# A fused recurrent layer and ternary feed-forward layer on eight cores: the row tiles between the two matmul layers in a ring of five quarters, rounded in place and transposed as 16-bit halves

## The chip, the cores and the metric

One Trainium2 chip runs one program on all 8 of its cores, with no communication between them: core c computes 1024 of the 2048 rows of sequence c // 2. The metric is device time in microseconds (us) of the slowest core.

## The reference

`x` is 4 x 2048 x 2048 in float32. It is layer-normalized to `xn`, which feeds a recurrent layer and a feed-forward layer; their product is added to `x`. Cut to what matters (`_L0_attn_ref` and `_L0_ffn_ref`):

```python
ssm = xn @ Wx                                  # 128 B, 128 C, 32 delta columns
gate = sigmoid(xn @ Wg + bg)                   # 2048 x 2048
delta = softplus(delta_bias[..., None] + B_ssm[..., None, :])
h_t = exp(delta_t * A) * h_{t-1} + delta_t**2  # 32 heads x 128 states
y = einsum('blhn,bln->blh', hs, C_ssm)
s = ((y[..., None] + xg * Dp).reshape(b, l, dm) * gate) @ Wo

def bit_linear(x, w, b, dim_in):
    x_q = activation_quant(simple_rms_norm(x, dim_in))   # round to -127..127, by row
    w_q = sign(w) * mean(abs(w))
    return einsum('bsd,od->bso', x_q, w_q) + b
h = gelu(bit_linear(xn, w1, b1, 2048), exact)  # w1: 8192 x 2048
g = silu(bit_linear(h, w2, b2, 8192))          # w2: 2048 x 8192
out = x + s * g
```

The quantization of `h` needs the root mean square and the largest magnitude of a whole row of 8192 values before any of them can be rounded.

## The kernel before

The program is written by hand engine by engine, each wait and semaphore included; the order of the calls is the order on the engine. TensorE is PE, VectorE DVE, ScalarE ACT, GpSimd POOL, and SP only issues DMAs. It has these stages.

1. Quantization and layer 1. For the core's 8 row tiles (128 rows) DVE computes the row factors, subtracts the mean into `vq`, scales and adds `MAGIC`, which rounds to an integer in float32 (L808), and subtracts `MAGIC` into the bfloat16 tile `k1b` (L814). PE transposes `k1b` and ACT copies it out to `k1T`. Layer 1 is 128 groups of 16 matmuls (L1057, weights `k1T`, moving data the signs of w1); each result goes to DRAM scratch `S1`. The projection with `Wx`, the scan over time and its sums run between these groups.
2. The gate: 16 chunks. PE multiplies `Wg` and `xn` (32 matmuls, L1142) and spreads `y` (L1153). ACT applies Sigmoid in PSUM (L664), DVE forms `sf` (L967) and multiplies into `yfB` (L971).
3. The output projection with `Wo`: 32 groups of 32 matmuls (`wo_group`, L1208) over 8 pieces of `Wo`. ACT copies each from PSUM to `sev` (L625), SP stores it to `ssc`.
4. The row tiles between the layers: the 8 tiles t of 128 rows x 8192. A tile lies in `row` (32 KB per partition) as four quarters c. Each quarter comes back from `S1` by an SP load (L407), which waits until the quarter before it in the same place has been rounded away. `z_step` (DVE, L908) applies scale and bias, `gelu` (ACT, L630), `largest` (DVE, L913), `square` with a row sum (ACT, L641); `row_factors` is six tiny DVE steps and a power on POOL (L1344); `rounding` scales and adds `MAGIC` (DVE, L940; from tile 4 on ACT, L692, for quarters 1 and 3) and subtracts it into small bfloat16 tiles `k2c` (two of 1024 columns per quarter, L949). `turn_rows` transposes each eighth with 8 PE transposes (L1166; the data are loaded as weights, the identity moves) into banks 4 and 5, and `evict_k2` (ACT, L651) copies it to `k2T[t]`, the weights of layer 2. On DVE a tile's steps stand in the order z z z z, largest x4, factors, rounding x4; tiles 0 and 1 and part of 2 are placed between the gate's chunks by the tables `ROW_DVE` and `ROW_ACT`, `wo_ahead` and `wo_between` place projection groups ahead of and between a tile's transposes.
5. Layer 2: 64 pieces of w2, each signed by ACT to fp8 (L718) and summed by DVE (L988), times 8 row tiles: 512 groups of 4 matmuls (`group2`, L1223). The groups of pieces 0 and 1 for tiles 0 to 5 stand between the transposes of tile 7. 16 of the pieces are signed early, kept in DRAM and read back for the last quarter. Silu, times s, plus x and the stores follow, most of it under the last groups.

SP's queue is in order too: the stores of `sev` (`wo_stores`) stand behind all four row loads of a tile, and the w2 loads behind all of them.

## Time and profile before

| | |
|---|---|
| three runs | 1472.44, 1472.86, 1517.82 us, median 1472.86 |
| the profiled execution | 1469.62 us, of which 1467.9 us is the span of the slowest core |
| spans of the eight cores | 1457.7 to 1467.9 us |
| mean granted TensorE clock | 0.962 to 0.965 |
| busy share of the span | PE 88%, DVE 65%, ACT 59%, POOL 4% |
| gate stage | 658 to 792 us |
| projection and row tiles 2 to 7 | 792 to 1024 us |
| layer 2 without a break | 1024 to 1461 us |

Busy shares are means over stages with different limits. The stage of the change is read by its stretches, by the order in time on each engine, and by what ended each idle stretch; "[7.60 <-DVE k2c L949]" at the end of a row means that the engine stood idle for 7.60 us before it, until that work of DVE was done. PEclk is the granted TensorE clock, 1.00 being 2.4 GHz.

### The profile page before, as it was taken

Reading aid. Unit: us, or ns where it says so; the run is one execution under the profiler, and the core shown is the slowest. Engines: PE = TensorE matmul, PEld = TensorE weight load, DVE = VectorE, ACT = ScalarE, POOL = GpSimd, SP = SyncE. Lnnn points to the kernel's source line nnn. Section 1 sums busy time; section 2 is a strip of 40 time slices with the busy share of each in tenths; the row PEclk is TensorE's granted clock in tenths of the full one; section 3 lists DMA queues with packets and bytes.
Section 4 is the critical chain, followed back from the end, with each engine's and each line's share of the span. In section 5 each row is a group of like instructions: output and inputs, shape, how many; then the busy total and the mean of one; then the engine's idle time right before and its main releaser. Section 6 shows DMA issues by size and latency. Waiting matters only on the chain.

```text
span 1467.9 us, 20281 instructions; the slowest of 8 cores (1457.7 to 1467.9 us)
## 1 busy us (share of the span) xinstructions
PE 1292.2 (88%) x6980; PEld 636.4 (43%) x6980; DVE 948.3 (65%) x886; ACT 859.0 (59%) x796; POOL 61.8 (4%) x102
## 2 busy tenths in 40 slices
PE   2789898899999999999899997614999999999997
PEld 1344444444333333334345886512444444444443
DVE  6861345326999999984889864687554444442454
ACT  4643577626888988864776757788444334332111
POOL 1110001000000000000000000000001001000000
PEclk9999999999999999999999999756999999999999
DMA  9977999934455445359766586633977667654996
GB/s 295 338 227 185 331 317 326 316 121 154 152 172 171 148 154 173 113 153 251 155 129 176 180 223 159 201 146 108 321 271 257 241 217 230 237 200 157 264 296 222
DMA packets 81780, 311.55 MB, mean 212 GB/s; under 512 B 9616, under 2 KB 17808, under 8 KB 55312
## 3 DMA queue, kind: packets, MB, share of 16 engines
q1 hardware_dynamic: 51760, 230.71, 47.8%
q0 software_dynamic: 8320, 41.69, 12.5%
q10 hardware_dynamic: 21600, 37.87, 6.9%
q8 instruction: 57, 0.93, 0.3%
q14 instruction: 43, 0.35, 0.1%
HBM read 269.60 MB, written 58.72 MB: 224 GB/s over the span
## 4 chain that ended last, share of the span: by engine, by line
PE 53%; DMA 12%; issue 12%; ACT 10%; DVE 10%; ACTq 1%; POOL 0%; DVEq 0%; SPq 0%; POOLq 0%
PE pm L1223 30%; PE pm L1057 10%; DMA w1f<-w1blk 6%; PE pm L1142 5%; DVE d L856 3%; PE pm L1105 2%; PE pm L1208 2%; DMA S1sc<-ev 2%; ACT absj L496 2%; PE pm L1166 2%; DVE sl L746 2%; DMA row<-S1sc 2%; DVE d L874 1%; DMA ssc<-sev 1%; ACT a L598 1%
## 5 line engine op out<-in xcount | busy, mean ns | idle before, releaser
L1057 PE MATMUL pm<-sl,k1T 128*128 128x512 bf16 x2048 | 466.8, 384 | 22.0 <-ACT k1T L548 22.0
L1223 PE MATMUL pm<-sg,k2T 128*128 128x512 fp8e4 x2048 | 444.9, 380 | 2.2 <-DMA sg<-sgsc 2.2
L1057 PEld LDWEIGHTS pm<-sl,k1T 128*128 128x128 bf16 x2048 | 195.8, 99 | 283.5 <-issue 68.3
L1223 PEld LDWEIGHTS pm<-sg,k2T 128*128 128x128 bf16 x2048 | 200.6, 98 | 244.4 <-issue 5.8
L988 DVE TENSOR_REDUCE aw<-w2f 128x1 f32<-128x2048 f32 x64 | 145.8, 2285 | 128.0 <-DMA w2f<-w2blk 127.8
L718 ACT ACTIVATE sg<-w2f 128x2048 fp8e4<-128x2048 f32 x46 | 87.9, 1910 | 165.0 <-PE pm L1223 154.7
L1142 PE MATMUL pm<-xnT_ow,WgB 128*128 128x512 bf16 x512 | 115.5, 383 | 3.3 <-DVE yfB L971 3.3
L1208 PE MATMUL pm<-WoB,yfB 128*128 128x256 bf16 x1024 | 114.4, 274 | 3.2 <-DVE yfB L971 3.1
L1166 PE MATMUL pm<-eyeb_t,k2c 128*128 128x128 bf16 x512 | 41.7, 242 | 77.7 <-DVE k2c L949 68.4
L1208 PEld LDWEIGHTS pm<-WoB,yfB 128*128 128x128 bf16 x1024 | 100.1, 98 | 15.5 <-issue 3.7
L496 ACT ACTIVATE absj<-w1f 128x2048 int8<-128x2048 f32 x48 | 91.1, 1898 | 11.9 <-DMA w1f<-w1blk 5.5
L651 ACT ACTIVATE k2T<-pm 128x1024 bf16<-128x1024 bf16 x64 | 61.9, 1022 | 41.2 <-PE pm L1166 41.2
L908 DVE SCALAR_TENSOR_TENSOR row<-row,a1col,b1B_t 128x2048 f32<-128x2048 f32 x32 | 74.6, 2348 | 16.5 <-DMA row<-S1sc 16.0
L754 DVE TENSOR_SCALAR ev<-pm 128x512 f32<-128x512 f32 x64 | 43.8, 685 | 62.0 <-PE pm L1057 52.2
L746 DVE TENSOR_SCALAR sl<-w1f 128x2048 bf16<-128x2048 f32 x48 | 58.1, 1210 | 32.9 <-DMA w1f<-w1blk 30.0
L598 ACT ACTIVATE a<-d,At_t 128x1024 f32<-128x1024 f32 x64 | 73.5, 1149 | 9.5 <-ACT d L594 0.4
L856 DVE TENSOR_TENSOR d<-eB,pm 128x1024 f32<-128x1024 f32 x64 | 77.5, 1210 | 2.4 <-PE pm L1117 2.3
L594 ACT ACTIVATE d<-d 128x1024 f32<-128x1024 f32 x64 | 67.1, 1049 | 18.1 <-ACT ev L515 14.1
L1142 PEld LDWEIGHTS pm<-xnT_ow,WgB 128*128 128x128 bf16 x512 | 49.3, 99 | 63.4 <-issue 8.6
L864 DVE TENSOR_TENSOR_SCAN d<-a,d,d 128x1024 f32<-128x1024 f32 x32 | 75.1, 2347 | 1.4 <-ACT d L600 1.1
L864 DVE TENSOR_TENSOR_SCAN d<-a,d 128x1024 f32<-128x1024 f32 x32 | 73.1, 2286 | 1.5 <-ACT d L600 1.2
L732 ACT ACTIVATE zb<-zb 128x512 f32<-128x512 f32 x32 | 20.1, 630 | 91.8 <-DVE zb L1031 91.8
(112 smaller groups left out, 1205.1 us busy)
## 6 DMA issues: line engine op xcount, KB each, us to landing
w1f<-w1blk SPq DMA_DIRECT2D x80, 1024.0 KB, 8.7
w2f<-w2blk SPq DMA_DIRECT2D x64, 1024.0 KB, 6.7
S1sc<-ev ACTq DMA_DIRECT2D x128, 256.0 KB, 3.6
row<-S1sc SPq DMA_DIRECT2D x32, 1024.0 KB, 7.4
xt<-x_sh POOLq DMA_DIRECT2D x8, 1024.0 KB, 10.5
WgB<-Wg POOLq DMA_DIRECT2D x16, 512.0 KB, 6.5
WoB<-Wo POOLq DMA_DIRECT2D x8, 1024.0 KB, 13.1
ssc<-sev SPq DMA_DIRECT2D x32, 256.0 KB, 2.5
```

The costliest lines, as they stand in the source:

```text
L496: e.activation(out=absj[:], in_=w1f[i % 3][:], func=AF.Abs, accum_out=aw1[:, q:q + 1]).then_inc(abs1, 1)
L598: e.activation(out=a[:], in_=d[:], func=AF.Exp, scale=At[:, h:h + 1]).then_inc(ex_done, 1)
L718: e.activation(out=sg2[q % 4][:], in_=w2f[i % 3][:], func=AF.Sign, saturate=False).then_inc(sgn2, 1)
L746: e.tensor_scalar(out=sl_of(ib)[:, (q % 4) * 2048:(q % 4 + 1) * 2048], in0=w1f[i % 3][:], scalar1=TINY, scalar2=-TINY, op0=ALU.min, op1=AL ...
L856: e.tensor_mul(d_t[r % 6][:], eB[:, half * TOWN:(half + 1) * TOWN], pm[:, 2048:3072]).then_inc(dm_done, 1)
L864: e.tensor_tensor_scan(out=d[:], data0=a_t[r % 3][:], data1=d[:], initial=d_t[(r - 1) % 6][:, TOWN - 1:TOWN] if r % 2 else 0.0, op0=ALU.mu ...
L908: e.scalar_tensor_tensor(out=rc, in0=rc, scalar=a1col[:, t:t + 1], in1=b1B[:, c * 2048:(c + 1) * 2048], op0=ALU.mult, op1=ALU.add).then_in ...
L988: e.reduce_sum(out=aw1[:, 64 + q:65 + q], in_=w2f[i % 3][:], axis=AX.X, apply_absolute_value=True).then_inc(abs2, 1)
L1057: m = e.matmul(bank(n % 4), k1T[:, k * TOWN + t * 128:k * TOWN + (t + 1) * 128], sl_of(ib)[:, k * 512:(k + 1) * 512], start=(k == 0), stop ...
L1142: m = e.matmul(gate_banks(c)[:, tc * 512:(tc + 1) * 512], WgB[wg_place(c)][:, k * 128:(k + 1) * 128], xnT_ow[:, k * TOWN + tc * 512:k * TO ...
L1208: m = e.matmul(wo_bank(u)[:, h * 256:(h + 1) * 256], yfB[:, k * TOWN + t * 128:k * TOWN + (t + 1) * 128], wo_place(p)[:, k * 256:(k + 1) * ...
L1223: m = e.matmul(bank2(t), k2T[t][:, ic * 128:(ic + 1) * 128], sg2[q % 4][:, c * 512:(c + 1) * 512], start=(ic == 0), stop=(ic == 63))
```

## The change

- `MAGIC` becomes 12582912 + 16384. The low 16 bits of the float32 word are then the integer k + 16384. The separate subtraction (`k1b`, `k2c`) is gone: PE transposes every other 16-bit half of the float32 tile (`low_halves`, a step of two bfloat16 elements), and the eviction reads PSUM as int16 and subtracts 16384 (`bias=-LOW`). In stage 1 `vq` becomes two buffers, which PE reads directly.
- `row` becomes a ring of five quarters (40 KB). Quarter n = 4t + c lies in place n % 5 and its load waits for the transposes of quarter n - 5. DVE's order per tile becomes: evictions 6 and 7 of the tile before, z1, z2, largest 0 or 1, z3, largest, z0 of the next tile, factors, four roundings, largest 0 of the next tile. DVE does all four roundings of every tile. Evictions 6 and 7 of each tile go to DVE, 0 to 5 stay on ACT.
- The projection groups between transposes are halves of 16 matmuls; 12 whole groups stand ahead of tile 5. ACT issues the stores of `sev`, each behind the next eviction; `sev` has two buffers.
- Four pieces of w2 are loaded (into `w2f[2]`), signed and summed between the steps of tiles 6 and 7, and their groups for tiles 0 to 5 stand between the transposes of tiles 5, 6 and 7.
- The gate is (tanh((v + bg) / 2) + 1) / 2: ACT does Tanh, DVE multiplies by (value + 1), and the eviction to `sev` halves.

The core of the diff:

```diff
-MAGIC = 12582912.0
+LOW = 16384.0
+MAGIC = 12582912.0 + LOW
-    ROW_DVE = [0, 1, 2, 4, 7, 10] + [2 * c for c in range(6, 16)]
-    ROW_ACT = [0, 1, 2, 3, 6, 8, 10, 14, 18, 20, 22, 24, 24, 28, 32, 36]
+    ROW_DVE = [0, 1, 5, 7, 10, 13, 16, 17, 20, 22, 25, 28, 31, 32, 35, 37]
+    ROW_ACT = [0, 1, 2, 4, 8, 9, 13, 15, 17, 19, 22, 23, 27, 29, 31, 33]
...
-        return {2: range(0, 5), 3: range(7, 14), 4: range(16, 23), 5: range(25, 32)}.get(t, range(0))
+        return {2: range(0, 3), 3: range(5, 10), 4: range(12, 17), 5: range(19, 31)}[t]
...
+    SIGN_AT = {78: 0, 89: 1, 98: 2, 103: 3}
+    ABS_AT = {93: 0, 97: 1, 108: 2, 112: 3}
...
-        row = sb("row", 102 * KB, INNER, F32)
-        k2c = [sb(f"k2c{i}", (134 + 2 * i) * KB, 1024, BF16) for i in range(4)]
+        row = sb("row", 102 * KB, 5 * 2048, F32)
+        row_low = row.bitcast(BF16)
...
+        def low_halves(words, k):
+            return words[:, k * 256:(k + 1) * 256:2]
+        def row_piece(t, c):
+            at = (4 * t + c) % 5
+            return row[:, at * 2048:(at + 1) * 2048]
+        def w2_place(i):
+            return w2f[2] if i < 4 else w2f[(i - 4) % 3]
+        def w2_before(i):
+            return i - 1 if i < 4 else i - 3 if i >= 6 else None
...
+            def row_load(n):
+                if n == 4:
+                    e.wait_ge(py_done, 32)
+                elif n >= 5:
+                    e.wait_ge(tp_done, 2 * (n - 5) + 2)
+                if n == 24:
+                    e.wait_ge(sq2_done, 24)
+                t, c = n // 4, n % 4
+                e.dma_start(out=row_piece(t, c), in_=S1_hbm[t][:, c * 2048:(c + 1) * 2048]).then_inc(row_in[n % 5], 16)
+            def w2_load(i):
+                if i == 0:
+                    e.wait_ge(wo_done, 28)
+                elif w2_before(i) is None:
+                    e.wait_ge(z_done, 32)
+                else:
+                    e.wait_ge(sgn2, SIGNS2[w2_before(i)])
+                    e.wait_ge(abs2, w2_before(i) + 1)
+                    if KEPT2[w2_before(i)]:
+                        e.wait_ge(sgk_set, KEPT2[w2_before(i)])
+                e.dma_start(out=w2_place(i)[:], in_=w2_hbm[ORDER2[i]]).then_inc(w2_in[i % 3], 16)
...
             def wo_evict(u):
                 e.wait_ge(wo_done, u + 1)
-                if u >= 3:
-                    e.wait_ge(s_out[u % 3], 16 * (u // 3))
-                e.activation(out=sev[u % 3][:], in_=wo_bank(u), func=AF.Copy).then_inc(sev_done, 1)
+                if u >= 2:
+                    e.wait_ge(s_out[u % 2], 16 * (u // 2))
+                e.activation(out=sev[u % 2][:], in_=wo_bank(u), func=AF.Copy, scale=0.5).then_inc(sev_done, 1)
+                if u >= 1:
+                    wo_store(u - 1)
...
-                e.activation(out=k2T[t][:, p * 1024:(p + 1) * 1024], in_=bank_bf(4 + n % 2), func=AF.Copy).then_inc(tev_done, 1)
+                e.activation(out=k2T[t][:, p * 1024:(p + 1) * 1024], in_=bank_int(4 + n % 2), func=AF.Copy,
+                             bias=-LOW).then_inc(tev_a, 1)
...
-                e.activation(out=gate_banks(c), in_=gate_banks(c), func=AF.Sigmoid, bias=bgc[:, c:c + 1]).then_inc(gt_done, 1)
+                e.activation(out=gate_banks(c), in_=gate_banks(c), func=AF.Tanh, scale=0.5,
+                             bias=bgh[:, c:c + 1]).then_inc(gt_done, 1)
...
             def rounding(t, c):
...
-                    e.tensor_scalar(out=k2c_place(n)[:], in0=row[:, (2 * c + p) * 1024:(2 * c + p + 1) * 1024],
-                                    scalar1=MAGIC, scalar2=None, op0=ALU.subtract).then_inc(q2_done, 1)
+                e.wait_ge(sq2_done, 4 * t + 4)
+                e.tensor_scalar(out=row_piece(t, c), in0=row_piece(t, c), scalar1=hs[:, 13:14], scalar2=MAGIC, op0=ALU.mult,
+                                op1=ALU.add).then_inc(q2_done, 1)
+
+            def evict_k2(t, p):
...
+                e.tensor_scalar(out=k2T[t][:, p * 1024:(p + 1) * 1024], in0=bank_int(4 + n % 2), scalar1=-LOW, scalar2=None,
+                                op0=ALU.add).then_inc(tev_d, 1)
...
-                e.tensor_mul(yfB[:, c * TOWN:(c + 1) * TOWN], sf[:], gate_banks(c)).then_inc(yf_done, 1)
+                e.scalar_tensor_tensor(out=yfB[:, c * TOWN:(c + 1) * TOWN], in0=gate_banks(c), scalar=1.0, in1=sf[:],
+                                       op0=ALU.add, op1=ALU.mult).then_inc(yf_done, 1)
...
             def turn_rows(t, j):
...
-                        m = e.transpose(bank_bf(4 + n % 2)[:, k * 128:(k + 1) * 128], k2c_place(n)[:, k * 128:(k + 1) * 128],
-                                        eyeb[:])
+                        m = e.transpose(bank_bf(4 + n % 2)[:, k * 128:(k + 1) * 128],
+                                        low_halves(row_low[:, at:at + 4096], 8 * (n % 2) + k), eyeb[:])
```

On PE, the end of tile 4's transposes to the end of tile 5's. `WoB` rows are projection matmuls (32 to a group), `eyeb_t` rows transposes, `sg` rows layer 2. Before:

```order
L1166 MATMUL pm<-eyeb_t,k2c_120 128x128 x8
L1166 MATMUL pm<-eyeb_t,k2c_118 128x128 x8
L1208 MATMUL pm<-WoB_128,yfB 128x256 x96
L1208 MATMUL pm<-WoB_129,yfB 128x256 x128
L1166 MATMUL pm<-eyeb_t,k2c_119 128x128 x8
L1166 MATMUL pm<-eyeb_t,k2c_120 128x128 x8
L1166 MATMUL pm<-eyeb_t,k2c_118 128x128 x8
```

and in the changed kernel:

```order
L1210 MATMUL pm<-eyeb_t,row 128x128 x16
L1250 MATMUL pm<-WoB_129,yfB 128x256 x48
L1250 MATMUL pm<-WoB_130,yfB 128x256 x128
L1250 MATMUL pm<-WoB_129,yfB 128x256 x128
L1250 MATMUL pm<-WoB_130,yfB 128x256 x96
L1210 MATMUL pm<-eyeb_t,row 128x128 x16
L1250 MATMUL pm<-WoB_130,yfB 128x256 x32
L1210 MATMUL pm<-eyeb_t,row 128x128 x16
L1271 MATMUL pm<-sg_0_142,k2T_131 128x512 x4
L1271 MATMUL pm<-sg_0_142,k2T_132 128x512 x4
L1210 MATMUL pm<-eyeb_t,row 128x128 x16
```

Seven whole groups stood ahead of tile 5's transposes and nothing between them; now twelve stand ahead, the last one behind the first pair of transposes, and layer 2 begins between the others.

On DVE, from tile 5's last rounding through tile 6's factors (L913/L946 are the maxima, L908/L941 the scale and bias, L985 the sums of w2, L980 the new evictions). Before:

```order
L949 TENSOR_SCALAR k2c_119<-row 128x1024
L949 TENSOR_SCALAR k2c_120<-row 128x1024
L949 TENSOR_SCALAR k2c_118<-row 128x1024
L908 SCALAR_TENSOR_TENSOR row<-row,a1col,b1B_t 128x2048 x4
L913 TENSOR_REDUCE hs<-row 128x1 x4
L919 TENSOR_REDUCE hs<-hs 128x1
L921 TENSOR_REDUCE hs<-hs 128x1
```

and in the changed kernel:

```order
L970 TENSOR_SCALAR row<-row,hs 128x2048 x4
L946 TENSOR_REDUCE hs<-row 128x1
L980 TENSOR_SCALAR k2T_136<-pm 128x1024 x2
L985 TENSOR_REDUCE aw_52<-w2f_141 128x1
L941 SCALAR_TENSOR_TENSOR row<-row,a1col,b1B_t 128x2048 x2
L946 TENSOR_REDUCE hs<-row 128x1
L941 SCALAR_TENSOR_TENSOR row<-row,a1col,b1B_t 128x2048
L985 TENSOR_REDUCE aw_52<-w2f_141 128x1
L946 TENSOR_REDUCE hs<-row 128x1 x2
L941 SCALAR_TENSOR_TENSOR row<-row,a1col,b1B_t 128x2048
L952 TENSOR_REDUCE hs<-hs 128x1
```

The four scale-and-bias steps and the four maxima no longer stand in blocks; the evictions of the tile before and two sums of w2 stand among them, and the next tile's first step stands ahead of the factors.

On ACT, around tile 5's evictions (L703 transposed eighths, L671 projection, L663 its store, L737 signs of w2, L679 Gelu), the changed kernel:

```order
L671 ACTIVATE sev_125<-pm 128x512
L663 DMA ssc<-sev_126 128x2x256
L671 ACTIVATE sev_126<-pm 128x512
L663 DMA ssc<-sev_125 128x2x256
L663 DMA ssc<-sev_126 128x2x256
L737 ACTIVATE sg_0_142<-w2f_141 128x2048
L703 ACTIVATE k2T_136<-pm 128x1024 x6
L694 ACTIVATE sqj_123,hs<-row 128x2048
```

The last projection eviction, both last stores and the first sign stand ahead of tile 5's evictions; before, the signs of pieces 0 and 1 stood in tile 7.

## Rows read from the trace of the kernel before

**Rows 1.** Stretches of the slowest core: us, busy (x) per engine, PEclk, DMA share, GB/s.

```profile
658.00:792.00 134.00, 126.82 (x676) 58.09 (x674) 101.28 (x88) 78.92 (x69) 8.40 (x15) 0.99 0.74 181
...
893.00:941.00 48.00, 37.21 (x352) 32.81 (x352) 27.41 (x27) 31.68 (x32) 1.58 (x3) 0.89 0.70 186
941.00:976.00 35.00, 7.31 (x64) 6.03 (x64) 26.86 (x24) 28.11 (x24) 0.54 (x1) 0.55 0.46 151
```

**Rows 2.** Waits of PE: who for whom, us in total, times, longest.

```profile
PE pm L1166 <- DVE k2c L949: 68.4, 7, 24.0
```

**Rows 3.** PE in order of time, gate stage: start us, us, work, xcount [idle before].

```profile
736.32 1.07 PE L1166 MATMUL pm<-eyeb_t,k2c 128*128 128x128 bf16 x16
737.22 7.07 PE L1142 MATMUL pm<-xnT_ow,WgB 128*128 128x512 bf16 x32
...
744.55 7.08 PE L1142 MATMUL pm<-xnT_ow,WgB 128*128 128x512 bf16 x32
...
795.31 17.63 PE L1208 MATMUL pm<-WoB,yfB 128*128 128x256 bf16 x160 [3.11 <-DVE yfB L971]
```

**Rows 4.** PE in order of time, from tile 5 to layer 2.

```profile
909.69 24.86 PE L1208 MATMUL pm<-WoB,yfB 128*128 128x256 bf16 x224
943.52 1.86 PE L1166 MATMUL pm<-eyeb_t,k2c 128*128 128x128 bf16 x16 [8.96 <-DVE k2c L949]
...
1011.61 4.66 PE L1223 MATMUL pm<-sg,k2T 128*128 128x512 fp8e4 x12
...
1016.99 2.75 PE L1223 MATMUL pm<-sg,k2T 128*128 128x512 fp8e4 x12
```

**Rows 5.** The chain that ended last, its longest pieces: start us, us, work.

```profile
19.72 15.12 DMA w1f<-w1blk
...
1024.12 323.75 PE pm L1223 x1500
...
1433.04 27.87 PE pm L1223 x128
```

**Rows 6.** DVE in order of time, tile 7.

```profile
985.30 9.77 DVE L908 SCALAR_TENSOR_TENSOR row<-row,a1col,b1B_t 128x2048 f32<-128x2048 f32 x4
994.99 8.86 DVE L913 TENSOR_REDUCE hs<-row 128x1 f32<-128x2048 f32 x4
...
1005.36 0.16 DVE L921 TENSOR_REDUCE hs<-hs 128x1 f32<-128x4 f32 x1 [1.25 <-ACT sqd L641]
...
1007.54 1.29 DVE L940 TENSOR_SCALAR row<-row,hs 128x2048 f32<-128x2048 f32 x1
```

**Rows 7.** DVE groups: forms, xcount, busy us, mean ns, idle before.

```profile
L949 DVE TENSOR_SCALAR k2c<-row 128x1024 bf16<-128x1024 f32 x64 | 42.2, 692 | 17.9 <-PE pm L1166 13.6 <-DVE row L940 4.0
...
L971 DVE TENSOR_TENSOR yfB<-sf,pm 128x1024 bf16<-128x1024 f32 x16 | 19.5, 1222 | 13.8 <-ACT pm L664 12.2 <-DVE sf L967 1.6
...
L761 DVE COPY xnT_ow<-pm 128x1024 bf16<-128x1024 bf16 x8 | 5.5, 692 | 16.4 <-PE pm L1067 16.4
```

**Rows 8.** ACT groups, same columns.

```profile
L651 ACT ACTIVATE k2T<-pm 128x1024 bf16<-128x1024 bf16 x64 | 61.9, 1022 | 41.2 <-PE pm L1166 41.2
L630 ACT ACTIVATE row<-row 128x2048 f32<-128x2048 f32 x32 | 60.6, 1910 | 3.3 <-DVE row L908 3.2
L641 ACT ACTIVATE sqd<-row 128x2048 bf16<-128x2048 f32 x24 | 45.8, 1910 | 1.9 <-ACT sqd L641 0.4
...
L625 ACT ACTIVATE sev<-pm 128x512 f32<-128x512 f32 x32 | 18.4, 596 | 19.8 <-DMA ssc<-sev 19.8
...
L664 ACT ACT_TABLE_LOAD x7 | 9.0, 1283 | 7.7 <-PE pm L1142 7.6
```

**Rows 9.** DMA of the row loads from issue to landing.

```profile
DMA to landing us min/median/max: 4.8/7.4/21.8
```

**Rows 10.** DVE waiting for a row load, tile 5.

```profile
915.63 2.35 DVE L908 SCALAR_TENSOR_TENSOR row<-row,a1col,b1B_t 128x2048 f32<-128x2048 f32 x1 [6.12 <-DMA row<-S1sc]
```

**Rows 11.** Weight loads of 4-byte elements on PE.

```profile
L1191 PEld LDWEIGHTS pm<-alphas,onesf 128*128 128x128 f32 x2 | 0.3, 188 | 0.2 <-issue 0.2
```

404 lines of the change are left out of this document (212 added, 192 removed).

## The prediction

> **What bounds the kernel now.** I first cut the slowest core's span into stretches [rows 1]. In the gate stage PE is busy 126.8 of 134 us; from 941 to 976 us it is busy 7.3 of 35, and its granted clock there is 0.55, the lower level of 1.2 GHz. The waits name the cause [rows 2]: transposes waiting 68.4 us for the rounded tiles of DVE. PE in order of time shows where [rows 4]: the last projection group ends at 909.69 + 24.86 = 934.6 us, and tiles 5, 6 and 7 follow one after another with little for PE to do. The chain of waits [rows 5] runs from 1024.1 us almost wholly through PE in layer 2: 1500 matmuls in 323.75 us, 0.2158 us each, 0.863 us per group of four. By 1024.1 us 9 of the 512 groups are done; 503 take 434.2 us, and PE ends at 1433.04 + 27.87 = 1460.9, so 2.6 us of waits lie in it, and 7.0 us of tail follow. At the start the chain goes through loads of w1 [rows 5], not through DVE.
>
> So the time is: when the transposes of tile 7 end, plus the groups then left. The sum follows PE to that point.
>
> **What costs nothing.** In stage 1 one DVE step of about 1.2 us per tile goes. The chain there is held by w1 loads and ACT, so I give it 0, at most 3 us of gain. The gate's factor of a half and the (value + 1) change no instruction count; the DVE multiply takes what it took (the L971 row, [rows 7]). Layer 2 keeps its loads and signs, and more pieces are ready at its start; 0.
>
> **The transposes.** Sixteen take 0.90 us: at 736.32 they start and the gate's matmuls follow at 737.22 [rows 3]. The weights are now read with a step of two elements. The trace has no such load. Below, 56 ns per transpose as now; above, the load of 4-byte weights, 188 ns [rows 11], which would be 3.0 us for sixteen. I take the lower, being the same number of 2-byte elements.
>
> **The new DVE evictions** read 1024 int16 values from PSUM. The nearest rows are the copy of 1024 bfloat16 values from PSUM, 692 ns, and a 1024-column operation on float32 in PSUM, 1222 ns [rows 7]. I take 0.7, the width being 16 bit. Here a rule speaks against the row: the Trainium skill (VectorE: DVE Perf Modes, Mode 2×_2P) says that a one-source operation gets both read ports only with its data in SBUF. What the row shows is explained by its Mode 2×_1P, 16-bit packing, which would hold for the eviction; if the other rule alone held, each would take 1.2 us, about 1 us per tile and 4 us in the sum.
>
> **The gate stage.** A chunk takes 744.55 - 737.22 = 7.33 us, sixteen 117.3, the eight pairs of transposes in it 7.2: 124.5. Before, 7.2 us of idle and a start at low clock made it 134. In the new order two first roundings (tiles 0 and 1) stand behind a maximum, the next tile's first step and the factors; by the DVE durations each comes 3 us after PE gets there. 130.7 us: the gate's matmuls end at 788.9, the projection starts at 792.4 instead of 795.3 [rows 3]. With Tanh the table loads between gate and Gelu (14 of 1.283 us, seven in front of each, one group in [rows 8]) may go; I take them as gone.
>
> **One row tile, steady.** DVE steps, back to back: scale and bias 9.77 / 4 = 2.4 with a wait in it, 2.3 without; maximum 8.86 / 4 = 2.2; factors from 1003.85 (end of the maxima) to 1007.54 less the 1.25 waited = 2.4; a rounding 1.3 [rows 6]. ACT: Gelu 1.8 to 1.9, square with read-out 2.1, eviction 1.0, projection eviction 0.6 [rows 8]. Put z1 at 0: z1, z2 to 4.5; maximum 1 to 6.7; z3 to 9.0; maximum 2 to 11.2. ACT's string square, Gelu, square, Gelu, square, Gelu with two projection evictions releases maximum 3 at 13.2; it ends at 15.4, z0 of the next tile at 17.7, factors at 20.1, roundings at 25, maximum 0 at 27.3. PE starts transposing at 21.4 and, with a half projection group (1.75 us) behind each 0.9, ends at 30.2; DVE's two evictions wait for it, to 31.5. **Period 31.5 us**, of which 3 is the new wait for evictions 6 and 7; everything on DVE queues behind it. Before, a tile took 35 (941 to 976, [rows 1]) with nothing for PE.
>
> **Projection and tiles 2 to 4.** A group is 3.5 us (17.63 / 5, [rows 3]). Tile 2's first rounding starts at 808.5 by the same steps, tile 3's at 840, tile 4's at 871.5. PE: three groups to 803, wait to 809.8, tile 2 with four halves 10.6 to 820.4; five groups to 837.9, wait to 841.3, to 851.9; five groups to 869.4, wait to 872.8, to 883.4; twelve less one groups and the first pair of tile 5, then the last: **929.8** instead of 934.6. Tile 5's roundings (903) are long done; PE, not DVE, binds here.
>
> **The last three tiles.** The last projection eviction, two stores, a sign and an eviction stand on ACT ahead of what PE's second pair needs (0.6 + 0.8 + 1.9 + 1.0 = 4.3; the two store issues lie between nothing and one small eviction each, and I take 0.8); the rest of tile 5 with six groups 6.6: 940.7. DVE: two evictions 0.9, then z, maxima and factors 18.1, a wait of 0.5 for Gelu behind the sign, and two sums of w2 priced as maxima, 4.5: rounding of tile 6 at 964.7. Transposes and three groups, begun at the low clock (twelve matmuls took 4.66 at it and 2.75 later [rows 4]), to 973.8. Tile 7 likewise, without a next tile: evictions 0.9, 20.8 to the rounding at 995.5, 1.3, and 12 us of transposes with six groups, at first at the low clock: **1008.8**. By then 24 groups are done. These two tiles stay bound by DVE and ACT: 68 us, in which PE has 20 us of groups and transposes.
>
> **The sum.** 488 groups x 0.863 = 421.2: 1430.0. Waits 2.6, tail 7.0: span 1439.6. The profiled execution was 1.7 over its span: 1441.3, against 1469.6, so 28 less. Row loads: quarter n now leaves only when quarter n - 5 has been transposed, so z1 waits for a load issued at 22.3 of the cycle, 9.2 us ahead; the median is 7.4 [rows 9]. For loads slower than that I add 1: 1442. The median of the runs shown is 3 above the profiled execution, and I forecast such a median: **1445 us**. Where the 28 comes from: 4.8 from the projection's end, and the rest from tiles 5 to 7: before 89.5 us (934.6 to 1024.1) less 9 groups inside, 81.7; now 79.0 less 24 groups, 58.3; so 23.4. What is late next is PE in layer 2 alone.
>
> **The rivals.**
> - *The rows run more smoothly than my string* (chance 0.25). ACT's evictions and DVE's overlap better, no wait of PE in front of tiles 2 to 4 (7 + 3.4 + 3.4 us), clock kept up (5 us). For: DVE is busy only 77% in the old tiles [rows 1], so the order matters more than the load. Against: each of those waits comes out of a dependence. 1445 - 19 = 1426.
> - *The small prices go the other way* (0.13): table loads stay and delay the gate as before (3.5 us), evictions at 1.2 us (4). 1452. The Trainium skill (ScalarE: Activation LUTs, Table sets) lists tanh with exp and with sigmoid, and gelu as the anchor of another set; by that list the loads would stay. The rows show only that Sigmoid and Gelu do not share one.
> - *The ring is too short: slower* (0.08). The row loads of tile 5 before were so late that DVE stood 6.12 us for one [rows 10]; the slowest took 21.8 us [rows 9]. Each us over 9.2 delays z1, and that counts in tiles 3, 4, 6 and 7: 4 us of total per us. It eats the whole gain from 16.2 us on; at 17 us the time is 1445 + 31 = 1476. The projection's weights load in the same stretches, as then. Against: then four row loads came at once, now one per 2.7 us.
> - *The strided weights are slow: slower* (0.05): +2.1 us for sixteen, 8.4 per tile on the same four tiles and tile 5: +42, 1487. If only partly so, the gain goes at 100 ns more per transpose.
> - *The early groups do nothing* (in the forecast's own range): if sign or load of a piece is late, PE waits inside tiles 6 and 7, where it has 48 us to spare; only more than that would show.
>
> **How the numbers follow.** My forecast has 0.49 and its own range is 1435 to 1456. Over all cases the range 1422 to 1480 leaves out 2 in 10: a smoother run below, a slow load or weight above. Two per cent, about what a measurement can tell here, is below 1443.4 or above 1502.3. Below lie the first rival and two fifths of the forecast: 0.45. Above lie ends of the last two: 0.05. Within: 0.50.
>
> **What the changed profile would show.** PE's transposes at 0.9 us for sixteen in the dense stretch; a DVE eviction of 0.7 us; no table load between gate chunks; the projection's start near 792 and its end near 930; PE waits in front of tile 5 gone and two long ones, in front of tiles 6 and 7, left; 1009 for the end of tile 7. Wrong if: PE waits for the evictions of ACT, DVE for row loads by more than 2 us per tile, or ACT stands for the landing of a store in front of evictions; each moves the end of tile 7.

## The result, and the profile after

The changed kernel took **1498.76 us** in the median (1492.44, 1496.56, 1500.95, 1509.24), the kernel before 1476.14 us beside it (1472.44 to 1517.82, four runs). The ratio is **1.0169**, 95% interval 1.0087 to 1.025: slower, and since the interval reaches past 1.02, whether by more than 2% stays unclear. The forecast was 1445 with a range to 1480. Times given here and below are medians of all executions, ratios leave out those in which a die ran at a lower clock, and of the run e8_before_act_stores below that leaves two of five, too few for an interval. The profiled execution took 1492.44 us; the page's head and its first rows:

```profile
span 1490.9 us, 20096 instructions; the slowest of 8 cores (1473.0 to 1490.9 us)
## 1 busy us (share of the span) xinstructions
PE 1306.9 (88%) x6980; PEld 640.6 (43%) x6980; DVE 914.9 (61%) x839; ACT 813.0 (55%) x759; POOL 61.4 (4%) x101
```

DVE and ACT are less busy than before (948.3 and 859.0 us), as the diff says, and the span is longer. So the time went into waits. All of what follows is core 6, the slowest. First the waits of ACT between 790 and 1060 us, then those of PE from 800 us on; the columns are who waits for what, us in total, times, longest.

```profile
ACT sev L671 <- DMA ssc<-sev: 44.5, 18, 6.4
ACT row L679 <- DVE row L941: 35.2, 11, 13.2
ACT k2T L703 <- PE pm L1210: 25.9, 13, 5.4
```

```profile
PE pm L1210 <- DVE row L970: 38.3, 5, 16.9
PE pm L1210 <- ACT k2T L703: 22.2, 5, 14.3
PE pm L1271 <- ACT sg L737: 14.5, 2, 13.3
```

The answer to [rows 2] is that the 68.4 us of PE behind DVE's rounding shrank to 38.3 (45.3 with the gate stage) and came back as 22.2 behind ACT's evictions and 14.5 behind a sign. And ACT stands for something that the changed code put there: 44.5 us for the landing of the projection's stores, where the kernel before had 19.8 [rows 8].

The chain of waits between 790 and 1060 us says how much of this is on the path (shares by line; then start us, us, what):

```profile
by line: DMA ssc<-sev 34.2%; issue 15.4%; DVE row L941 8.6%; PE pm L1271 6.3%; PE pm L1210 6.0%; ACT row L679 5.1%; DMA row<-S1sc 4.1%; DVE hs L946 3.7%; DVE row L970 2.4%; ACT k2T L703 2.2%; ACT sg L737 1.3%; DVE aw L985 1.2%; DVE k2T L980
...
821.63 11.76 DMA ssc<-sev
...
876.00 9.08 DMA ssc<-sev
...
932.38 11.04 DMA row<-S1sc
```

A third of the chain, some 92 of 270 us, is a 256 KB store under way. The chain counts each store from its issue; for 44.5 us of it ACT stood idle. ACT in order of time (start us, us, engine, line, operation, idle before) shows the mechanism at its densest; ACTq is ACT's own DMA issue:

```profile
951.71 0.60 ACT L671 ACTIVATE sev<-pm 128x512 f32<-128x512 f32 x1 [3.37 <-DMA ssc<-sev]
951.78 0.37 ACTq L663 DMA_DIRECT2D ssc<-sev  x1
954.00 0.60 ACT L671 ACTIVATE sev<-pm 128x512 f32<-128x512 f32 x1 [1.69 <-DMA ssc<-sev]
954.07 0.37 ACTq L663 DMA_DIRECT2D ssc<-sev  x1
956.29 0.60 ACT L671 ACTIVATE sev<-pm 128x512 f32<-128x512 f32 x1 [1.69 <-DMA ssc<-sev]
...
967.09 0.60 ACT L671 ACTIVATE sev<-pm 128x512 f32<-128x512 f32 x1 [5.58 <-DMA ssc<-sev]
...
974.20 0.60 ACT L671 ACTIVATE sev<-pm 128x512 f32<-128x512 f32 x1 [1.68 <-DMA ssc<-sev]
```

Two buffers, and each store issued behind the next eviction: when eviction u is due, the store of u-2 has only just been issued, behind eviction u-1. So most of these evictions of 0.60 us come 2.3 us apart (two took 3.9 and 6.2), and ten of them, from the one at 947.77, take 26.4 us. What is queued behind them on ACT gets late, and PE with it:

```profile
948.49 3.65 PE L1250 MATMUL pm<-WoB,yfB 128*128 128x256 bf16 x32 [3.12 <-ACT sev L671]
...
960.33 3.66 PE L1250 MATMUL pm<-WoB,yfB 128*128 128x256 bf16 x32
978.30 1.93 PE L1210 MATMUL pm<-eyeb_t,row 128*128 128x128 bf16 x16 [14.31 <-ACT k2T L703]
...
1001.48 4.54 PE L1271 MATMUL pm<-sg,k2T 128*128 128x512 fp8e4 x12 [13.33 <-ACT sg L737]
1011.55 1.86 PE L1210 MATMUL pm<-eyeb_t,row 128*128 128x128 bf16 x16 [5.53 <-DVE row L970]
...
1043.79 1.86 PE L1210 MATMUL pm<-eyeb_t,row 128*128 128x128 bf16 x16 [16.85 <-DVE row L970]
```

The last projection group ended at 964.0 us, not at 929.8, the first roundings of tiles 2, 3 and 4 came at 817.9, 858.6 and 898.9 (forecast 808.5, 840, 871.5), and tile 7's transposes ended at 1055.3, not at 1008.8.

The ten evictions began late for another reason too. DVE and ACT just before them:

```profile
943.51 2.35 DVE L941 SCALAR_TENSOR_TENSOR row<-row,a1col,b1B_t 128x2048 f32<-128x2048 f32 x1 [10.97 <-DMA row<-S1sc]
945.95 1.91 ACT L679 ACTIVATE row<-row 128x2048 f32<-128x2048 f32 x1 [13.18 <-DVE row L941]
```

The load of tile 6's first quarter waits in `row_load` for the last square of tile 5 (`if n == 24`), left at 932.38 us, 0.4 us behind the issue of a 1 MB piece of `Wo`, and landed 11.04 us later. DVE's step stood for it, the Gelu for that step, and the evictions behind the Gelu in ACT's queue.

The theory to be tested, **A**: the landings in ACT's queue cost the gain. Rivals: **B**, the row loads come too late for a ring of five (the 11.0 us just shown); **C**, the early pieces of w2 come in the wrong order (13.33 us for the second sign). And one smaller question: this core's gate stage began at 662.4 us, 4.2 later than the slowest core's before. Does the new first stage cost that?

### The profile page after: what moved, and what is told of

Same layout as the page of the kernel before. It is cut to its first block, busy times and chain, and to the rows that moved or that the text cites. A ratio compares the mean times of both kernels' runs of the same rounds, so it can differ in the third digit from the quotient of the medians.

```text
span 1490.9 us, 20096 instructions; the slowest of 8 cores (1473.0 to 1490.9 us)
## 1 busy us (share of the span) xinstructions
PE 1306.9 (88%) x6980; PEld 640.6 (43%) x6980; DVE 914.9 (61%) x839; ACT 813.0 (55%) x759; POOL 61.4 (4%) x101
## 4 chain that ended last, share of the span: by engine, by line
PE 53%; DMA 14%; DVE 13%; issue 11%; ACT 8%; ACTq 1%; DVEq 0%; POOL 0%; SPq 0%; POOLq 0%
PE pm L1271 29%; PE pm L1100 13%; DMA ssc<-sev 6%; PE pm L1185 4%; DMA w1f<-w1blk 4%; DVE d L887 3%; DVE row L941 2%; PE pm L1148 2%; DMA S1sc<-ev 2%; PE pm L1210 2%; DVE sl L782 2%; ACT absj L534 1%; DVE d L905 1%; ACT row L679 1%; ACT a L637 1%
## 5 line engine op out<-in xcount | busy, mean ns | idle before, releaser
L1271 PE MATMUL pm<-sg,k2T 128*128 128x512 fp8e4 x2048 | 451.3, 383 | 19.1 <-ACT sg L737 14.5
L985 DVE TENSOR_REDUCE aw<-w2f 128x1 f32<-128x2048 f32 x64 | 145.7, 2284 | 121.6 <-DMA w2f<-w2blk 121.6
L757 ACT ACTIVATE sg<-w2f 128x2048 fp8e4<-128x2048 f32 x44 | 84.0, 1909 | 159.9 <-PE pm L1271 147.6
L1250 PE MATMUL pm<-WoB,yfB 128*128 128x256 bf16 x1024 | 121.4, 282 | 7.0 <-DVE yfB L1015 3.5
L1210 PE MATMUL pm<-eyeb_t,row 128*128 128x128 bf16 x512 | 40.9, 242 | 67.5 <-DVE row L970 45.3
L679 ACT ACTIVATE row<-row 128x2048 f32<-128x2048 f32 x32 | 61.0, 1907 | 56.0 <-DVE row L941 56.0
L946 DVE TENSOR_REDUCE hs<-row 128x1 f32<-128x2048 f32 x32 | 72.7, 2280 | 18.1 <-ACT row L679 18.1
L941 DVE SCALAR_TENSOR_TENSOR row<-row,a1col,b1B_t 128x2048 f32<-128x2048 f32 x32 | 74.6, 2343 | 11.0 <-DMA row<-S1sc 11.0
```

The lines of the kernel that those rows point to most:

```text
L757: e.activation(out=sg2[q % 4][:], in_=w2_place(i)[:], func=AF.Sign, saturate=False).then_inc(sgn2, 1)
L941: e.scalar_tensor_tensor(out=row_piece(t, c), in0=row_piece(t, c), scalar=a1col[:, t:t + 1], in1=b1B[:, c * 2048:(c + 1) * 2048], op0=ALU. ...
L985: e.reduce_sum(out=aw1[:, 64 + ORDER2[i]:65 + ORDER2[i]], in_=w2_place(i)[:], axis=AX.X, apply_absolute_value=True).then_inc(abs2, 1)
L1250: m = e.matmul(wo_bank(u)[:, h * 256:(h + 1) * 256], yfB[:, k * TOWN + t * 128:k * TOWN + (t + 1) * 128], wo_place(p)[:, k * 256:(k + 1) * ...
L1271: m = e.matmul(bank2(t), k2T[t][:, ic * 128:(ic + 1) * 128], sg2[q % 4][:, c * 512:(c + 1) * 512], start=(ic == 0), stop=(ic == 63))
```

## The experiments

One table first, since all verdicts are read from it. A single core is a poor witness here: in one execution the eight cores enter the gate stage up to 16 us apart. So the stages are taken from all cores: for each event the median over the eight, in the profiled execution, and the differences of those (us). "Gate" is from its first matmul to the projection's first, "rows" from there to the last transpose of tile 7, "layer 2" from there to the start of the last group's last matmul. The ratio is to the kernel before, with its interval.

| kernel | gate begins | gate | rows | layer 2 | ratio |
|---|---|---|---|---|---|
| before | 655.4 | 135.8 | 228.7 | 437.3 | 1 |
| changed | 658.1 | 139.1 | 253.6 | 428.6 | 1.0169 (1.0087 to 1.025) |
| e1_no_stores | 655.9 | 138.9 | 222.4 | 426.2 | 0.9912 (0.9887 to 0.9938) |
| e2_own_store | 657.0 | 137.6 | 241.3 | 424.6 | 1.0004 (0.998 to 1.0028) |
| e3_four_bf16 | 659.6 | 137.6 | 223.6 | 424.4 | 0.9875 (0.9847 to 0.9903) |
| e4_stage1_before | 659.3 | 138.7 | 252.3 | 425.3 | 1.0126 (1.0094 to 1.0159) |
| e6_before_tanh | 655.8 | 129.6 | 226.1 | 436.0 | 0.9958 (0.9935 to 0.9981) |
| e7_no_early_pieces | 655.6 | 137.7 | 205.2 | 445.7 | 0.9936 (0.9907 to 0.9965) |
| e8_before_act_stores | 655.0 | 136.0 | 252.1 | 439.2 | see there |
| e9_sums_moved | 657.0 | 138.3 | 217.8 | 423.9 | 0.9866 (0.9839 to 0.9893) |
| e10_all_three | 659.0 | 133.5 | 218.6 | 426.6 | 0.9791 (0.9758 to 0.9823) |
| e11_stage1_in_best | 659.9 | 133.7 | 218.3 | 424.3 | 0.9807 (0.9781 to 0.9833) |
| e12_turns_later | 655.3 | 133.5 | 249.7 | 427.5 | 1.009 (1.0064 to 1.0116) |
| e13_two_bf16 | 659.9 | 139.8 | 242.3 | 425.0 | 1.0028 (1.0003 to 1.0052) |

**The stores left out of the changed kernel.**

```diff
-                if u >= 2:
-                    e.wait_ge(s_out[u % 2], 16 * (u // 2))
+                if u >= 2:
+                    e.wait_ge(sev_done, u - 1)
                 e.activation(out=sev[u % 2][:], in_=wo_bank(u), ...
-                if u >= 1:
-                    wo_store(u - 1)
```

> The changed kernel with the 32 stores of the projection's output left out (the last part reads pieces of x in place of s, of the same size), so ScalarE's evictions wait for no landing. Theory A (each eviction of the projection stands in ScalarE's queue for the landing of the store two before it, 68.9 us of such waits on core 6, 92 us of the chain between 790 and 1060): the projection ends near 930, not 964, the last transposes of tile 7 near 1010 to 1020, not 1055, and the time falls by 35 to 45 us, to 1452 to 1465 us. Rival B (the row loads come late, because five quarters are too few and the weight loads of the projection stand in their way; 10.97 us of it at 943.5): the time falls by at most 10 us and VectorE's waits for row loads take the place. Rival C (the early w2 pieces come in the wrong order on ScalarE, 13.3 us of waiting for sign 1 at 1001): the fall is 20 to 25 us and TensorE still stands over 10 us for a sign.

Measured: 1465.94 us, ratio 0.9912, 1 us above theory A's range. (The 68.9 us in the expectation, and the 69 in the next, are not what the trace shows: ACT's waits for landings are 44.5 us.) The rows stage falls from 253.6 to 222.4 us; these 31 us go with the stores, be it by the wait for them or by their traffic, which the runs below take apart in part. Row loads still hold DVE for 4.7 us, in place of 11.0, so rival B is at most a small part. PE still stands 13.3 us for the second sign: rival C's wait is there, and the gain came without touching it. That it costs nothing is argued, not shown: right behind it PE stands for DVE's rounding again (5.53 and 16.85 us in the changed kernel), and no run shortens the sign's wait alone.

**Each store behind its own eviction.**

```diff
-                if u >= 1:
-                    wo_store(u - 1)
-                if u == 31:
-                    wo_store(31)
+                wo_store(u)
```

> The changed kernel with each store of the projection issued right behind its own eviction, not behind the next one; still two buffers in ScalarE's queue. Theory A: each landing (2.1 to 6 us) starts one eviction earlier; in the run of ten evictions behind one another the spacing falls from 2.3 us to about 1.5, and where they stand apart (about 4 us) most of a landing is covered. The waits for landings fall from 69 us to about 30, the time by 15 to 25 us, to 1474 to 1484. Against it: the store now waits for its own eviction's end (0.6 us each, 20 us of ScalarE's time); if that decides, the time stays within 5 us of 1499. Rivals B and C: no change beyond 5 us.

Measured: 1480.67 us, ratio 1.0004, as theory A said. Waits for landings on the slowest core:

```profile
ACT sev L671 <- DMA ssc<-sev: 31.0, 10, 8.3
```

Over the eight cores they are 13.1 to 31.0 us, where the changed kernel has 44.5 to 54.4. A store issued one eviction earlier gives 12 us of the rows stage back, with as many buffers and as many bytes, though the landings got longer (median 5.0 us in place of 2.5). So it matters when the landing is waited for.

**Four bf16 buffers in the place of two fp32 ones.**

```diff
-        sev = [sb(f"sev{i}", (2 + 2 * i) * KB, 512, F32) for i in range(2)]
+        sev = [sb(f"sev{i}", (2 + i) * KB, 512, BF16) for i in range(4)]
...
-                if u >= 2:
-                    e.wait_ge(s_out[u % 2], 16 * (u // 2))
+                if u >= 4:
+                    e.wait_ge(s_out[u % 4], ...)     # the store of u - 4
```

> The changed kernel with the projection's output stored in bf16 and evicted into four buffers of 1 KB in the place of two of 2 KB; order and queues unchanged. Theory A: the landing of four before is over by the time the buffer comes round, waits for landings fall under 10 us, and the time comes within 6 us of the kernel without the stores: 1452 to 1468. If the stores cost by their traffic and not by the wait, it lies halfway. Rivals B and C: under 10 us of change.

Measured: 1459.87 us, ratio 0.9875, **faster than before** (by less than 2%, but the interval ends at 0.9903), and the full gain of leaving the stores out while storing everything. ACT's waits between 790 and 1060 us on its slowest core:

```profile
ACT row L679 <- DVE row L942: 32.6, 13, 8.5
ACT k2T L704 <- PE pm L1211: 24.1, 13, 5.3
ACT sev L671 <- PE pm L1251: 18.1, 10, 3.8
...
ACT sev L671 <- DMA ssc<-sev: 3.1, 1, 3.1
```

The evictions now wait for PE, not for the DMA. In order of time PE ends the projection and starts tile 5's second pair with 4.46 us of waiting where the changed kernel had 14.31; the forecast had 4.3:

```profile
949.48 1.93 PE L1211 MATMUL pm<-eyeb_t,row 128*128 128x128 bf16 x16 [4.46 <-ACT k2T L704]
...
973.69 5.05 PE L1272 MATMUL pm<-sg,k2T 128*128 128x512 fp8e4 x12 [13.33 <-ACT sg L738]
983.75 1.87 PE L1211 MATMUL pm<-eyeb_t,row 128*128 128x128 bf16 x16 [5.01 <-DVE row L971]
...
1016.35 1.86 PE L1211 MATMUL pm<-eyeb_t,row 128*128 128x128 bf16 x16 [16.82 <-DVE row L971]
```

These landings are not shorter (median from issue to landing 4.6 us against 2.5 in the changed kernel, perhaps as several now overlap); they are only not waited for.

**Half the bytes, the same waits**, to tell the traffic from the wait: bf16, but two buffers.

```diff
-        sev = [sb(f"sev{i}", (2 + 2 * i) * KB, 512, F32) for i in range(2)]
+        sev = [sb(f"sev{i}", (2 + 2 * i) * KB, 512, BF16) for i in range(2)]
```

> The changed kernel with the projection's output stored in bf16, but still in two buffers, each store one eviction late: half the bytes, the same waits. With four such buffers the ratio was 0.9875. Theory A (the wait for the landing costs, not the traffic): a landing of half the bytes is a little shorter, the waits on ScalarE stay over 40 us, and the ratio is 1.010 to 1.017. If the traffic costs: 1.000 or less.

Measured: 1482.00 us, ratio 1.0028: between the two expectations, and below the one of theory A. ACT still waits 38.9 us in 14 places on the slowest core, and the rows stage is 242.3 us. A landing now has a median of 2.0 us in place of 2.5, and the 38.9 us are just under the 40 that theory A asked for. So of the 30 us of the rows stage between the changed kernel and the one with four buffers, 11 go with the bytes at two buffers and 19 only with the buffers; by the ratios (1.0169, 1.0028, 0.9875) the bytes bring about half. Whether they do so by a shorter landing or by leaving room for the row and weight loads is not told apart, and no run has more buffers with the bytes unchanged. My expectation counted the waits and gave the bytes too little.

**The stores alone, put into the kernel before**: two buffers, stores in ACT's queue behind the next eviction, everything else as it was (diff as in the change's `wo_store` and `wo_evict`).

> The kernel before with one part of the change alone: the projection's output in two buffers, not three, each store issued from ScalarE's queue behind the next eviction, not from SyncE's. Theory A: the same waits arise in the old kernel, 40 us or more of landings on ScalarE, which stands ahead of Gelus, squares and k2T evictions; since the old kernel has some room there, 15 to 40 us slower (1.010 to 1.027). If the waits hurt only in the new order of the work (the tiles' halves, the ring), under 5 us (below 1.004).

Measured: 1498.04 and 1494.55 us, against 1469.65 to 1480.32 for the kernel before on that chip, so about 1.5% slower, as theory A said. The rows stage grows from 228.7 to 252.1 us, almost what the changed kernel has (253.6). Its waits of ACT:

```profile
ACT sev L625 <- DMA ssc<-sev: 47.2, 12, 13.6
```

The same few lines cost 23.4 us of the rows stage in the old order too, without ring, halves or early pieces. The edit takes the buffer away and moves the store at once, so the share of each is open here. With the runs above, theory A is shown from both sides.

**The first stage put back**, in the changed kernel and in the fastest version.

```diff
-                e.tensor_scalar(out=vq[L % 2][:], in0=vq[L % 2][:], scalar1=c_(18), scalar2=MAGIC, ...).then_inc(k1_done, 1)
+                e.tensor_scalar(out=vq[:], in0=vq[:], scalar1=c_(18), scalar2=MAGIC - LOW, ...).then_inc(st, 1)
...
+                e.tensor_scalar(out=k1b[L % 2][:], in0=vq[:], scalar1=MAGIC - LOW, scalar2=None,
+                                op0=ALU.subtract).then_inc(k1_done, 1)
```

> The changed kernel with only the first stage put back: one fp32 buffer for the scaled rows, a bf16 copy in two buffers, contiguous transposes and bf16 evictions. On core 6 the gate stage of the changed kernel began 4.2 us later than before (662.4 against 658.2). If the new first stage is the cause, the gate stage begins 3 to 4 us earlier and the time is 1494 to 1496 us; if not (the clock, or the records of one execution), the two stay within 1 us, near 1499.

> The fastest version so far (0.9791 of the kernel before) with the first stage put back as it was: one fp32 buffer, a bf16 copy, contiguous transposes, bf16 evictions. On the profiled core of the changed kernel the gate stage had begun 4.2 us late, but over all eight cores its start has a median of 658.1 us in the changed kernel, 659.3 with the first stage put back in it and 655.4 in the kernel before, from cores that lie 12 us apart. Theory: the first stage neither costs nor gives; the ratio is 0.977 to 0.982. Rival: the new first stage costs 3 to 4 us, and this version reaches 0.975 to 0.977.

Measured: 1495.90 us (1.0126), and 1450.07 us (0.9807, against 0.9791 with the new stage). The gate begins at 659.3 and 659.9 us in the median core with the old stage, at 655.3 to 659.9 in the nine kernels with the new one. The first of these times lies where the expectation had put it if the new first stage were the cause, but the gate stage did not begin earlier; the second lies in the range for no effect. The intervals overlap and neither sign repeats: the first stage is worth nothing that can be measured here, and the 4.2 us are within the spread of the cores.

**The tanh gate alone, in the kernel before.**

```diff
-                e.activation(out=gate_banks(c), in_=gate_banks(c), func=AF.Sigmoid, bias=bgc[:, c:c + 1])
+                e.activation(out=gate_banks(c), in_=gate_banks(c), func=AF.Tanh, scale=0.5, bias=bgh[:, c:c + 1])
```

> The kernel before with the tanh gate alone. Seven of the table loads of 1.28 us between the gate's chunks go (9 us of ScalarE in the gate stage), TensorE stood 3.3 us for yfB there. Theory: ScalarE has slack, the gate stage ends at most 2 us earlier: 0.998 to 1.001. If ScalarE bound the gate stage: 0.995 or less.

Measured: 1467.80 us, ratio 0.9958, and the gate is 129.6 us in place of 135.8. The ratio lies between my two expectations, and the 6.2 us of the stage are three times what I had allowed: the table loads on ACT did hold the gate stage. Of PE's 7.2 us of halts in it before (3.3 for `yfB`, 3.2 for `k2c`, 0.7 for `sf`) none is left, and one of 1.95 us for weights is new:

```profile
713.06 3.61 PE L1148 MATMUL pm<-xnT_ow,WgB 128*128 128x512 bf16 x16 [1.95 <-DMA WgB<-Wg]
```

This result raised a question that the changed profile had hidden: the change has the tanh gate too, and its gate takes 139.1 us. PE in order of time in the changed kernel:

```profile
717.48 1.05 PE L1210 MATMUL pm<-eyeb_t,row 128*128 128x128 bf16 x16 [3.42 <-DVE row L970]
718.41 5.29 PE L1185 MATMUL pm<-xnT_ow,WgB 128*128 128x512 bf16 x16
...
728.29 1.07 PE L1210 MATMUL pm<-eyeb_t,row 128*128 128x128 bf16 x16
729.20 3.62 PE L1185 MATMUL pm<-xnT_ow,WgB 128*128 128x512 bf16 x16
...
770.46 1.86 PE L1210 MATMUL pm<-eyeb_t,row 128*128 128x128 bf16 x16 [3.63 <-DVE row L970]
772.12 5.76 PE L1185 MATMUL pm<-xnT_ow,WgB 128*128 128x512 bf16 x16
```

The two halts are those of the forecast. But the sixteen matmuls behind each take 5.29 and 5.76 us where sixteen take 3.62 at full clock, and the second halt's transposes 1.86 in place of 1.06. In stretches (us, busy per engine, then granted clock):

```profile
660.00:700.00 40.00, 40.00 (x187) 16.91 (x186) 23.84 (x18) 14.70 (x13) 3.50 (x7) 1.00 0.90 244
700.00:740.00 40.00, 36.58 (x210) 17.43 (x209) 28.41 (x25) 21.41 (x19) 2.92 (x6) 0.96 0.96 216
740.00:780.00 40.00, 36.37 (x180) 16.71 (x179) 32.67 (x28) 21.16 (x20) 2.71 (x5) 0.91 0.49 95
```

A part of the second and third stretch thus ran at the lower level, 1.2 GHz, the rest at 2.4. The halts cost 7.05 us themselves and 1.67 + 0.80 + 2.14 = 4.6 us behind them. In the run with the tanh gate alone the same two stretches have 1.00, and the sixteen matmuls behind its halt of 1.95 us took 3.61.

**The eight turns of the gate stage half a chunk later**, where their roundings are done.

```diff
-    TURN_MID = {7: (0, 1), 8: (0, 3), 13: (1, 1), 14: (1, 3)}
-    TURN_END = {6: (0, 0), 7: (0, 2), 12: (1, 0), 13: (1, 2)}
+    TURN_MID = {7: (0, 0), 8: (0, 2), 13: (1, 0), 14: (1, 2)}
+    TURN_END = {7: (0, 1), 8: (0, 3), 13: (1, 1), 14: (1, 3)}
```

with two entries of `ROW_ACT` (13 to 11, 27 to 25) so that ACT's evictions follow.

> The changed kernel (1.0169 of the kernel before) with the eight turns of the gate stage half a chunk later and nothing else. Theory: the gate stage takes 129 to 132 us in place of 139 (median of the cores), but the stores' landings still set the projection stage, which began earlier only; of the 8 us some 5 to 8 reach the end: ratio 1.011 to 1.014. Rival: as the waits for landings absorb it, no gain (1.016 or more).

Measured: 1490.74 us, ratio 1.009 (1.0064 to 1.0116), a little below the range that theory gave; the rival falls. The gate is 133.5 us, a gain of 5.6, not of 7 to 10. The halts for DVE are gone; a wait of 4.5 us for a piece of the gate's weights (`WgB`), which the halt had covered, came up in the place of the first.

**The early pieces of w2 taken out of the version with four buffers**: no sign, sum or group of layer 2 before tile 7 is done.

> The version with four bf16 store buffers (0.9875 of the kernel before), without early w2 pieces: no group of the second layer, no sign and no sum before tile 7's last rounding; the first w2 piece is loaded early, the next two when b1 is done with. Theory: 24 groups at 0.863 us (20.7 us of TensorE) move behind tile 7, against which three to four sums of 2.28 us leave VectorE's chain and two signs of 1.9 us ScalarE's; the first signs then come 3 to 5 us late. Net 12 to 16 us slower: 0.995 to 0.999. Rival C (the early pieces cost on VectorE and ScalarE what they give to TensorE): 0.985 to 0.990.

Measured: 1462.24 us, ratio 0.9936, between the two expectations, against 0.9875 with them. So the early pieces help, by 9 us in the ratios, whose intervals just do not meet; in the two profiled executions rows and layer 2 together differ by 3 us, which is less than the spread of the cores. The expected 12 to 16 us were too many. Without them the rows stage is 18.4 us shorter (205.2 against 223.6) and layer 2 is 21.3 us longer. The 18.4 is more than the sums' 9.1 us on DVE, so most of what the 24 groups save at the end is paid before it.

**Three of the sums off that chain.** A sum of w2 (2.28 us) lies between DVE's row steps; two go where DVE stands anyway, one to the end.

```diff
-    SIGN_AT = {78: 0, 89: 1, 98: 2, 103: 3}
-    ABS_AT = {93: 0, 97: 1, 108: 2, 112: 3}
+    SIGN_AT = {78: 0, 89: 1, 101: 2, 105: 3}
+    ABS_AT = {91: 0, 106: 1, 112: 2, 120: 3}
```

> The version with four bf16 store buffers (0.9875 of the kernel before), with the sums of the four early w2 pieces moved on VectorE: the first into the 29 us in which VectorE stands ahead of tile 5's last evictions, the second into the 3.1 us ahead of tile 6's, the last behind tile 7's roundings; two signs and the loads 1 to 3 moved to suit. In that version tiles 6 and 7 run on VectorE's chain, and three of these sums (2.28 us each) lay on it. Theory: the chain is VectorE's, tile 7's first rounding comes 5 to 7 us earlier, and the ratio is 0.983 to 0.985. If ScalarE's Gelus and squares bound the two tiles instead, the gain is under 2 us (0.986 to 0.988). TensorE's wait of 13.3 us for the second sign stays about the same or moves to the wait for the rounding, since the sign does not bound.

Measured: 1453.69 us, ratio 0.9866 (0.9839 to 0.9893) against 0.9875 before it. That is not the 0.983 to 0.985 of the theory but what the rival said (0.986 to 0.988), though the interval holds both. In the profiled execution the rows stage is 5.8 us shorter; of the times alone nothing can be told. PE's long waits after the gate stage changed sides (for DVE's rounding 20.7 us in place of 29.4, for signs 20.3 in place of 14.5), their sum hardly.

**All three together**: four buffers, moved sums, later turns.

> The version with four bf16 store buffers and moved sums (0.9866 of the kernel before), with the eight turns in the gate stage half a chunk later, each pair where its rounding is done, and ScalarE's evictions of them moved to suit. In that version TensorE halts 3.43 and 3.63 us there for the roundings, and the half chunk behind each halt takes 4.80 and 5.28 us in place of 3.40, with a granted clock of 0.96 and 0.91 between 700 and 780 us; the kernel before with the tanh gate alone ran the same stage without a halt, at a clock of 1.00, from the gate's start to the projection's in 129.6 us (median of the cores) against 138.3 here. Theory: the halts and what the clock gives up after them go, the stage takes 129 to 132 us, and the ratio is 0.980 to 0.983. Rival: VectorE's chain of the first two tiles sets the stage, the wait moves to yfB or the evictions: over 136 us and a ratio of 0.985 or more.

Measured: 1448.35 us, ratio **0.9791** (0.9758 to 0.9823), the fastest of all, 2.1% below the kernel before (the interval reaches from 1.8 to 2.4%) and 3.7% below the change. The expectation was 0.980 to 0.983. PE around the first and the second turn of its slowest core:

```profile
717.36 4.92 PE L1187 MATMUL pm<-xnT_ow,WgB 128*128 128x512 bf16 x16 [4.75 <-DMA WgB<-Wg]
722.12 1.06 PE L1212 MATMUL pm<-eyeb_t,row 128*128 128x128 bf16 x16
...
769.80 1.05 PE L1212 MATMUL pm<-eyeb_t,row 128*128 128x128 bf16 x16
770.69 3.62 PE L1187 MATMUL pm<-xnT_ow,WgB 128*128 128x512 bf16 x16
```

The second halt is gone with its tail, the first has become the weight load. That load is what an engineer would move next; no run did.

## Why the prediction was wrong

It was wrong in direction: 1445 forecast, the chance of a slowdown over 2% put at 0.05, the measured time 18.8 us above the range.

- **The step that failed is the price of a projection eviction on ACT.** "One row tile, steady" puts two of them at 0.6 us each between square and Gelu, "The last three tiles" puts "the last projection eviction, two stores" at 0.6 + 0.8. I priced what each instruction does when it runs, and asked nowhere when the buffer that it writes comes free. The row with the answer was on hand: 19.8 us of landings at three buffers [rows 8]. The diff took one buffer away and issued each store one eviction later; both move the landing into the wait. Measured: 44.5 us of waits, and a rows stage of 253.6 us (median of the cores) in place of 216.4.
- **"PE, not DVE, binds here"**, for tiles 2 to 4, failed as a consequence: ACT held the tiles, through the landings. "One row tile, steady" forecast 31.5 us from one tile's roundings to the next one's. The roundings of tiles 3 and 4, in the changed kernel and then with four buffers:

```profile
858.64 4.88 DVE L970 TENSOR_SCALAR row<-row,hs 128x2048 f32<-128x2048 f32 x4 [0.18 <-DVE hs L964]
...
898.94 4.87 DVE L970 TENSOR_SCALAR row<-row,hs 128x2048 f32<-128x2048 f32 x4 [0.18 <-DVE hs L964]
```

```profile
852.29 4.87 DVE L971 TENSOR_SCALAR row<-row,hs 128x2048 f32<-128x2048 f32 x4 [0.18 <-DVE hs L965]
...
883.79 4.88 DVE L971 TENSOR_SCALAR row<-row,hs 128x2048 f32<-128x2048 f32 x4 [0.18 <-DVE hs L965]
```

  It is 40.3 us with the landings and 31.5 without, so the rest of that string held there (from tile 2 to 3 it was 33.8). With four buffers the stage is 223.6 us, so 7 of the 37 us missing lie elsewhere: on that run's slowest core 4.5 before the projection's end and 2.7 behind it.
- **The words "twelve less one groups"** are wrong: twelve whole groups and the first pair precede the last one. The sum counts so, and 929.8 follows.
- **The gate stage** was mis-sized: forecast 134.2 us to the projection's start, measured 139.1. The two halts came, at 3.4 and 3.6 us for the 3 forecast; the slow matmuls behind them, 4.6 us, were not in the sum, though I had priced just that for tiles 6 and 7.
- **The last three tiles** from the point where tile 5's second pair had its eviction: forecast 68.1 us from the end of tile 5 to that of tile 7, measured 69.6 (985.7 to 1055.3). This part held, for the changed kernel as it ran; it begins behind the landings.
- **Transposes** of 16-bit halves: 16 in 0.9 us (x16 at 728.29, the gate's matmuls at 729.20), as taken. That rival falls.
- **DVE's evictions and the table loads** in the changed kernel, by group (busy us, mean ns, idle before):

```profile
L671 ACT ACTIVATE sev<-pm 128x512 f32<-128x512 f32 x32 | 18.9, 592 | 46.1 <-DMA ssc<-sev 44.5 <-PE pm L1250 1.6
L980 DVE TENSOR_SCALAR k2T<-pm 128x1024 bf16<-128x1024 int16 x16 | 10.5, 686 | 64.3 <-PE pm L1210 64.3
...
L724 ACT ACT_TABLE_LOAD x1 | 1.3, 1283 | 7.4 <-PE pm L1185 7.4
```

  L671 is the failed term in one row: 592 ns of work each, as forecast, and 44.5 us in front of it. L980 took 686 ns each for 1024 int16 values from PSUM, as the copy's row said.
- **"Layer 2"** of 488 groups: forecast 423.8 us to the last matmul's start, measured 428.6, and 424 to 428 in the other versions that have the early pieces.
- **The ring too short** (0.08) was the larger of my two rivals on the slower side. One row load did hold DVE for 11.0 us in the changed kernel and ACT behind it, so this rival came true in one place. But with four buffers all row loads together still held DVE for 8.3 us and the loss was gone. The side was lost to another mechanism, which the last paragraph of the prediction names ("ACT stands for the landing of a store in front of evictions") and to which I had given neither a price nor a chance.

What stays open: why a landing takes 2.1 us at one time and 11.8 at another (821.63 in the chain). Weight and row loads run in those stretches, but no run took them away one by one. Also open is the largest idle stretch of DVE: it stands 30.5 us in the changed kernel and 29.1 with four buffers for PE, ahead of tile 5's last two evictions. Until PE transposes tile 5, a ring of five has no place for tile 6's second quarter; no run had a longer ring or another order there.
